# Entry loads of each stage moved into the stage before it, and the product keys folded inside the mixer scan

## The edit

Every stage but the first two gets an entry: the tiles of its weights (and in three cases of its first tokens), which are taken while the stage before it still runs, and loaded there. To make room for this, stages take their SBUF alternately from the left and from the right end. The constant fills move with them. The second meeting of a stage is gone. The folding of the keys leaves the product-key stage: four pieces are computed in chunks 4 to 7 of the mixer scan, each with 8 matmuls and one copy on ScalarE, stored to HBM and loaded again in layer 1. The diagonals of the first block of the state-space scan are made by GpSimd in the stage before, not by ScalarE; that scan's last pair is weighed by VectorE instead of GpSimd, and its `dt` tile becomes four tiles. The core of the diff, with blank lines dropped:

```diff
-    def __init__(self, nc, tag, slots=1):
-        self.nc, self.tag, self.scope, self.nums = nc, tag, ExitStack(), []
+    def __init__(self, nc, tag, slots=1, side="left"):
+        self.nc, self.tag, self.scope, self.nums, self.side = nc, tag, ExitStack(), [], side
         self.slots = [Slot(self, n) for n in range(slots)]
     def sb(self, name, shape, dt=F32):
-        return self.scope.enter_context(self.nc.sbuf_tensor(f"{self.tag}_{name}", shape, dt))
+        return self.scope.enter_context(self.nc.sbuf_tensor(f"{self.tag}_{name}", shape, dt, side=self.side))
...
+class Folding:
+    PIECES, FIRST = 4, 4
+    def __init__(self, chip, st):
+        self.chip, self.io, self.wk_out = chip, chip.io, chip.dr["wk"]
+        self.wq, self.keys, self.wk = st.sb("fold_wq", [P, NH, P]), st.sb("fold_keys", [P, NH, NK]), st.sb("fold_wk", [P, NH * NK])
+        self.loaded, self.folded, self.copied = st.mark("fold_loaded", 2 * DMA), st.mark("folded"), st.mark("fold_copied")
+        self.stored = st.mark("fold_stored", DMA)
+    def piece(self, c):
+        return c - self.FIRST if 0 <= c - self.FIRST < self.PIECES else None
+    def sync(self, S, c):
+        done, coming = self.piece(c), self.piece(c + 1)
+        if done is not None:
+            S.wait_ge(*self.copied.at(done))
+            S.dma_start(self.wk_out[:, done * NH * NK:(done + 1) * NH * NK], self.wk[:, :]).then_inc(self.stored.sem, DMA)
+        if coming is not None:
+            kt, half = coming // 2, coming % 2
+            heads = slice(half * NH, (half + 1) * NH)
+            S.dma_start(self.wq[:, :, :], self.io["L1_ffn_w_q"].rearrange("(g p) n -> p g n", p=P)[:, heads, kt * P:(kt + 1) * P]
+                        ).then_inc(self.loaded.sem, DMA)
+            S.dma_start(self.keys[:, :, :], self.io["keysT"][:, heads, :]).then_inc(self.loaded.sem, DMA)
+    def tensor(self, T_, c, context):
+        n = self.piece(c)
+        if n is None:
+            return
+        T_.wait_ge(*self.loaded.at(n))
+        T_.wait_ge(*context.copied.at(c - 1))
+        for q in range(NH):
+            m = T_.matmul(self.chip.bank[1][:, q * NK:(q + 1) * NK], self.wq[:, q, :], self.keys[:, q, :], start=True, stop=True)
+        m.then_inc(self.folded.sem, 1)
+        T_.wait_ge(*self.copied.at(n))
+    def scalar(self, A, c):
+        n = self.piece(c)
+        if n is None:
+            return
+        A.wait_ge(*self.folded.at(n))
+        if n:
+            A.wait_ge(*self.stored.at(n - 1))
+        A.copy(self.wk[:, :], self.chip.bank[1][:, :]).then_inc(self.copied.sem, 1)
...
+class Layer0Entry:
+    def __init__(self, chip, host):
+        self.io = chip.io
+        self.st = Stage(chip.nc, "l0", side="right")
+        sb, FB = self.st.sb, F // P
...
+    def fill_vector(self, V):
+        V.memset(self.lb[:, :], 0.0).then_inc(self.lb_cleared.sem, 1)
+        V.memset(self.am[:, :, :], 0.0)
+        self.attention.fill_vector(V)
...
+        S.wait_ge(*self.lb_cleared.at(0))
...
+    context, folding, rest = Context(chip, st), Folding(chip, st), Layer0Entry(chip, st)
...
+            if c == 2:
+                rest.load(S)
+            folding.sync(S, c)
         S.wait_ge(*context.stored.at(B - 1))
         store(S, CHUNKS - 1)
         for n in range(2):
             S.wait_ge(*stored[n].at(CHUNKS // 2 - 1))
+        S.wait_ge(*rest.loaded.at(0))
+        S.wait_ge(*folding.stored.at(3))
...
+            if t % CH == 1:
+                folding.tensor(T_, t // CH, context)
...
+            if t % CH == 3:
+                folding.scalar(A, t // CH)
...
     def vector(V):
+        rest.fill_vector(V)
...
+            if n == 4:
+                inputs.load(S)
+            if n == 8:
+                for b in range(4):
+                    S.wait_ge(*at.stored[b].at(0))
+                    inputs.load_tokens(S, b)
         for b in range(B - 5, B):
             S.wait_ge(*at.stored[b % 5].at(b // 5))
+        S.wait_ge(*inputs.loaded.at(0))
...
-    at.fill_gpsimd(G)
-    V.memset(lb[:, :], 0.0).then_inc(lb_cleared.sem, 1)
-    V.memset(am[:, :, :], 0.0)
-    at.fill_vector(V)
...
-    S.wait_ge(*weights.at(0))
-    st.meet()
...
+    def load_scan(S):
+        for b in range(2):
+            S.wait_ge(*st.slots[b].scan_stored.at(0))
+        for loads in scan.loads():
+            for tile, src in loads:
+                S.dma_start(tile, src).then_inc(scan.loaded.sem, DMA)
+            yield
...
+    scan.gpsimd(nc.gpsimd)
+    scan.scalar(nc.scalar)
+    scan.vector(nc.vector)
...
+    def loads(self):
+        each = [(s, g) for s in range(self.NS) for g in range(self.G)]
+        yield ([(flat(self.neg_a[:, :, :]), self.io["a_log4"]), (self.dpar[:, :], self.io["L1_attn_D_param"].rearrange("(j p) -> p j", p=P))]
+               + [(flat(self.bT[:, g, :, :]), self.dr["bT"][g]) for g in range(self.G)]
+               + [(flat(self.dxT[:, g, :, :]), self.dr["dxT"][g]) for g in range(self.G)])
+        for half in (each[:4], each[4:]):
+            yield [self.dt_of(self.dt, 0, s, g, 0) for s, g in half]
+        for half in (each[:4], each[4:]):
+            yield [self.c_of(self.c_all, 0, 0, s, g) for s, g in half]
+    def gpsimd(self, G):
+        G.wait_ge(*self.loaded.at(0))
+        NB = self.NS * self.NQ
+        for g in range(self.G):
+            for t in range(NT):
+                b = self.bT[:, g, t, 0:NB].rearrange("p (n s) -> p s n", s=self.NS)
+                for s in range(self.NS):
+                    G.tensor_tensor(self.diag[:, g, t, s, :, :], rep(self.chip.ident[:, :], 1, self.NQ), rep(b[:, s, :], 2, P), ALU.mult)
...
+            if u % 2 == 0 or (i, k, u) == (GROUPS - 1, BLOCKS - 1, UN - 1):
...
+        last = (UN // 2 - 1) % 4
+        c_there(V, GROUPS - 1, BLOCKS - 1, (BLOCKS - 1) % 2)
+        V.wait_ge(summed, four(GROUPS - 1, BLOCKS - 1, FOUR - 2))
+        V.wait_ge(scanned, GROUPS * JOBS)
+        V.tensor_tensor(ch[last][:, :, :, :, :].rearrange("p j g n t -> p j (g n t)"), h[last][:, :, :, :, :].rearrange("p j g n t -> p j (g n t)"),
+                        rep(whole(c_all[(BLOCKS - 1) % 2]), 1, 2), ALU.mult).then_inc(last_weighed, 1)
...
+                if i == 1 and k == 5:
+                    attention.load(S)
...
+            if n == 4:
+                keys.load(S)
+            if n == 8:
+                for b in range(2):
+                    S.wait_ge(*at.stored[b].at(0))
+                keys.load_tokens(S)
...
+    def load(self, S):
+        for tile, src in ((flat(self.wk[:, :, :]), self.dr["wk"]), (self.bg[:, :], self.io["L1_ffn_bn_gamma"].rearrange("(k p) -> p k", p=P)),
+                          (self.bb[:, :], self.io["L1_ffn_bn_beta"].rearrange("(k p) -> p k", p=P)),
+                          (self.down[:, :, :, :], self.io["downT"].rearrange("(k p) (j e) -> p k j e", p=P, e=P))):
+            S.dma_start(tile, src).then_inc(self.loaded.sem, DMA)
+    def tokens(self, a, n):
+        return a.rearrange("b t c -> (b t) c")[bass.ds(n * P, P), :]
+    def load_tokens(self, S):
+        for n in range(self.AHEAD):
+            S.dma_start(self.x[n][:, :], self.tokens(self.dr["x3"], n)).then_inc(self.loaded.sem, DMA)
...
-        S.dma_start(wq[:, :, :], io["L1_ffn_w_q"].rearrange("(g p) n -> p g n", p=P)).then_inc(keys_loaded.sem, DMA)
-        S.dma_start(keys[:, :, :], io["keysT"]).then_inc(keys_loaded.sem, DMA)
-        for n in range(3):
-            load_x(n)
-        S.dma_start(bg[:, :], io["L1_ffn_bn_gamma"].rearrange("(k p) -> p k", p=P)).then_inc(norms_loaded.sem, DMA)
-        S.dma_start(bb[:, :], io["L1_ffn_bn_beta"].rearrange("(k p) -> p k", p=P)).then_inc(norms_loaded.sem, DMA)
-        S.dma_start(down[:, :, :, :], io["downT"].rearrange("(k p) (j e) -> p k j e", p=P, e=P)).then_inc(tables_loaded.sem, DMA)
-        S.dma_start(up[:, :, :], io["upT"]).then_inc(tables_loaded.sem, DMA)
+        S.dma_start(up[:, :, :], io["upT"]).then_inc(up_loaded.sem, DMA)
...
-        T_.wait_ge(*keys_loaded.at(0))
-        for kt in range(KC):
-            for half in range(2):
-                fold(half, kt)
...
-        for kt in range(KC):
-            for half in range(2):
-                V.wait_ge(*folded.at(0, kt * 2 + half + 1))
-                V.tensor_copy(wk[:, kt, half * 512:(half + 1) * 512], bank[3 + kt * 2 + half][:, :]).then_inc(fold_copied.sem, 1)
...
```

More of the change, by code:

```diff
@@ L1679, in layer0_rest, with __init__, load, load_tokens @@
     st.end()
-def ssm_inputs(chip):
-    nc, io, dr, bank = chip.nc, chip.io, chip.dr, chip.bank
[L1686 to L1691, removed]
+    return inputs
+class SsmInputsEntry:
+    def __init__(self, chip, host):
+        self.io, self.dr = chip.io, chip.dr
+        self.st = Stage(chip.nc, "si", 4)
+        sb = self.st.sb
+        self.nw, self.win = sb("nw", [P, KC]), sb("win", [P, KC, 2 * INNER])
+        self.cw, self.cb, self.db = sb("cw", [P, IB, KW]), sb("cb", [P, IB]), sb("db", [P, IB])
+        self.wdt, self.wbc = sb("wdt", [P, IB, INNER]), sb("wbc", [P, IB, 2 * N])
```

(105 more changed lines are left out.)

267 lines of the change are left out of this document (150 added, 117 removed).

## The program it belongs to

```python
x = x + L0_attn(layernorm(x))              # scan over 256 tokens, 16 heads with a 16x16 state each, group norm, gate
x = x + L0_xattn(layernorm(x), ctx, ctx)   # causal cross attention, 16 heads of 16
x = x + L0_ffn(layernorm(x))               # 8 LoRA experts, top 1
x = x + L1_attn(layernorm(x))              # state-space scan, 512 channels x 64 states
x = x + L1_xattn(layernorm(x), ctx, ctx)
x = x + L1_ffn(layernorm(x))               # product keys, below

# L1_ffn: batch norm over all 4096 tokens, then
q = (xn @ w_q.T).reshape(b, s, 2, NH, KD)            # 2 halves x 8 heads x 128
sim = einsum('pbnhd,hkpd->pbnhk', q, keys_p)         # 64 keys per half and head
scores, idx = top_k(sim, 8)                          # then the 8 best of 64 sums of pairs
hmid = sigmoid(sc) * gelu(inputs . down[indices])
out = hmid . up[indices]
```

## Where the time went without the edit

| | before |
|---|---|
| median of 3 runs | 6941.28 us (6938.4 to 6949.07) |
| profiled execution, span | 6935.4 us |
| TensorE (PE) busy | 5943.9 us (86%) |
| VectorE (DVE) busy | 5661.9 us (82%) |
| ScalarE (ACT) busy | 3428.7 us (49%) |
| GpSimd (POOL) busy | 3360.6 us (48%) |
| mixer scan | about 245 to 1268 us |
| rest of layer 0 | about 1268 to 2172 us |
| inputs of the state-space scan | about 2172 to 2557 us |
| state-space scan | about 2557 to 4946 us |
| layer 1 cross attention | about 4946 to 5558 us |
| product keys | 5558 to 6935 us |

### One profiled run, no edit

How to read it: one execution, slowest core, us unless ns; L and a number is a source line. 1 busy time by engine, 2 the same in 40 slices (tenths; PEclk the granted TensorE clock), 3 DMA queues, 4 the chain that set the end, 5 groups by cost and what they waited for, 6 DMA issues and landing times. The chain is left out here.

```text
span 6935.4 us, 178610 instructions
## 1 busy us (share of the span) xinstructions
PE 5943.9 (86%) x76196; PEld 4332.4 (62%) x76196; DVE 5661.9 (82%) x10282; ACT 3428.7 (49%) x7490; POOL 3360.6 (48%) x1395
## 2 busy tenths in 40 slices
PE   5466656589997979999999999999788879999999
PEld 4455555477776755555555555555466568888888
DVE  8899999555554869999999999999666667888786
ACT  4333333233331458888888888878355512222221
POOL 1133333211110119999999999999522122232222
PEclk8777777799998999999999999999899989999999
DMA  2221111211111340112112121111111010000000
GB/s 90 73 51 49 45 41 46 72 33 33 33 31 61 128 136 24 45 37 67 42 40 48 37 57 46 45 39 36 54 53 54 29 72 8 8 8 10 8 8 6
DMA packets 385826, 312.44 MB, mean 45 GB/s; under 512 B 169443, under 2 KB 354790, under 8 KB 384646
## 3 DMA queue, kind: packets, MB, share of 16 engines
q1 hardware_dynamic: 382566, 300.75, 15.0%
q10 hardware_dynamic: 2464, 0.26, 0.0%
HBM read 193.93 MB, written 106.95 MB: 43 GB/s over the span
## 5 line engine op out<-in xcount | busy, mean ns | idle before, releaser
L2095 POOL TENSOR_TENSOR ss_ch<-ss_h,ss_c_all 128x2048 f32<-128x2048 f32 x512 | 2330.5, 4624 | 140.2 <-DVE ss_h L2121 130.3
L2121 DVE TENSOR_TENSOR_SCAN ss_h<-ss_decay,banks 128x1024 f32<-128x1024 f32 x1024 | 2256.2, 2266 | 80.8 <-PE banks L2014 80.0
L2014 PE MATMUL banks<-ss_diag,ss_dxT 128*32 128x256 f32 x32768 | 1969.7, 381 | 47.1 <-ACT ss_diag L2064 29.6
L2014 PEld LDWEIGHTS banks<-ss_diag,ss_dxT 128*32 128x32 f32 x32768 | 1007.5, 110 | 829.5 <-DVE ss_h L2121 197.3
L2073 ACT ACTIVATE ss_decay<-ss_dt,ss_neg_a 128x510 f32<-128x510 f32 x2048 | 1358.2, 710 | 250.8 <-DVE ss_h L2121 250.8
L630 PE MATMUL banks<-ms_rprod,ident 128*128 128x128 f32 x2048 | 465.6, 399 | 429.0 <-POOL ms_rprod L721 429.0
L2408 POOL TENSOR_TENSOR pk_blockhot<-pk_onehot,pk_parts 128x2048 bf16<-128x2048 bf16 x96 | 345.4, 3626 | 934.6 <-DVE pk_parts L2649 934.6
L2064 ACT ACTIVATE ss_diag<-ident,ss_bT 128x128 f32<-128x128 f32 x2048 | 694.7, 387 | 192.4 <-PE banks L2014 184.3
L630 PEld LDWEIGHTS banks<-ms_rprod,ident 128*128 128x128 f32 x2048 | 431.7, 258 | 457.5 <-POOL ms_rprod L721 391.5
L721 POOL TENSOR_TENSOR ms_rprod<-ms_S,ms_R 128x512 f32<-128x512 f32 x256 | 324.8, 1269 | 755.1 <-DVE ms_prod L740 753.2
L2021 PE MATMUL banks<-ss_ch,ss_stacked 128*32 128x256 f32 x8192 | 635.4, 382 | 47.2 <-POOL ss_ch L2095 46.9
(11 more groups left out here) (315 smaller groups left out, 9633.7 us busy)
## 6 DMA issues: line engine op xcount, KB each, us to landing
ss_c_all<-keep_cn SPq DMA_DIRECT2D x512, 64.0 KB, 2.2
ss_dt<-keep_dt SPq DMA_DIRECT2D x256, 128.0 KB, 4.0
keep_v<-ms_cx_values SPq DMA_DIRECT2D x32, 512.0 KB, 2.8
l_va<-keep_v SPq DMA_DIRECT2D x32, 512.0 KB, 4.1
l_kf<-keep_k SPq DMA_DIRECT2D x32, 256.0 KB, 3.3
keep_x<-l_x SPq DMA_DIRECT2D x32, 256.0 KB, 2.1
keep_xc<-si_xc SPq DMA_DIRECT2D x16, 512.0 KB, 3.9
keep_zs<-si_zs SPq DMA_DIRECT2D x16, 512.0 KB, 4.8
```

Of the source, the lines that this page charges most:

```text
L2014: m = T_.matmul(inp[u % 2][s * CB:(s + 1) * CB, g, :, t * P:(t + 1) * P], inputs[i % 2][0][:, g, t, u * CB:(u + 1) * CB], diag[slot][:, g, ...
L2095: G_.tensor_tensor(ch[u // 2 % 4][:, :, :, :, :].rearrange("p j g n t -> p j (g n t)"), h[u // 2 % 4][:, :, :, :, :].rearrange("p j g n t ...
L2121: V.tensor_tensor_scan(whole(h[u // 2 % 4][:, u % 2, :, :, :]), whole(decay[u % 4]), whole(inp[u % 2]), 0.0, ALU.mult, ALU.add).then_inc(s ...
```

## Measured

Faster: a run takes 1.2% less time than it did.

| | before | after |
|---|---|---|
| median of 4 runs each, same chip | 6943.82 us (6938.4 to 6949.07) | 6860.4 us (6854.07 to 6861.62) |
| ratio after / before | | 0.9878 [0.9866, 0.989] |
| profiled execution, span | 6935.4 us | 6859.8 us |
| PE / DVE busy | 5943.9 / 5661.9 us | 5949.1 / 5668.2 us |
| ACT / POOL busy | 3428.7 / 3360.6 us | 3421.5 / 3368.6 us |

The kernel is 83 us faster, 1.2%, where 70 us were forecast. No engine's busy time changed by more than 8 us, so the gain is idle time. The timeline, cut at the same instructions in both traces, says where it went; each row runs from the start of one instruction to the start of another, with start times taken to 0.1 us.

A forecast was written before the change was run, and what follows sets the result against it. Transfers were taken to bound the kernel at its stage borders, with no engine computing. Savings of 78.5 us at five borders, less 8 us added to the mixer scan, took 6941.3 to 6871 us, range 6850 to 6900.

The forecast's parts named there:

- The product keys' 21 us: Border into the product keys: load and folding take 9.23 + 13.93 us, perhaps 2 of it hidden; 21 us go.
- the folding in the mixer scan: Mixer scan's chain: four ScalarE copies, some 0.6 us each, possibly waiting for TensorE; 2 us a piece, 8 us added.
- the border into the state-space scan: Between scan inputs and state-space scan: transfers and ScalarE's diagonals fill 2557 to 2574 us; 14 us go.
- The other borders: Into layer 0, scan inputs, layer 1 and product keys: hidden loads and other border work save 17.5, 15, 11 and 21 us.
- nothing gives the gain back later: After the borders: the scans keep their pace, so none of the 78.5 us saved at borders is lost later.

## Looking back

### Why the prediction was right, and where it was not

The main cause: the kernel is faster because the loads at five stage borders, which had run while the engines stood idle, now run during the stage before, together with some work that had stood at the borders. By the timeline the borders shrank by 18.2, 17.0, 20.5, 11.4 and 21.4 us, 88.5 us in all, and the median fell by 83 us, from 6943.8 to 6860.4. 78.5 us had been forecast for the borders and 6871 us for the kernel, within 6850 to 6900. Not all of the 88.5 us is loads: ScalarE's first diagonals were 9.4 us, the folding matmuls some 13, the second meetings some 4, and weighing the last pair by VectorE 2; that leaves, as an estimate, some 60 us for the transfers.

- **The loads, not the meetings.** Put after the meeting again, with a second meeting behind them, layer 0's weight loads alone made that border 38.3 us instead of 20.7 and the kernel 6876.3 us; the state-space scan's loads and diagonals together cost 25 us at theirs, 4.8 us more than before the change, since all loads were waited for there. Four second meetings with nothing between them added some 4 us in all. At the borders into the scan inputs and into layer 1 no kernel put the loads back, so there the cause is read from the timeline alone.
- **The host stages do not feel the transfers.** The mixer scan took 1007.7 us without layer 0's loads and 1007.8 us with them; the scan inputs 348.9 us without the later loads and 348.9 us with them. The rest of layer 0 took 0.9 us more than before, but 0.7 us of that had come within its first 152 us, and the loads for the next stage are issued 309 us into it.
- **The product keys' 21 us** were right: with the keys folded there again the border took 21.4 us more, and the kernel 6878.6 us.
- **Mis-sized: the folding in the mixer scan**, forecast at 2 us a piece, 8 us in all. It cost nothing that the traces show, under 0.3 us. The copy of 0.58 us had been counted as if on the chain of the tokens, with a wait for TensorE before it; but TensorE was through before the copy was due (the matmuls of a piece took 1.9 us where 3 had been counted), and ScalarE idles some 2.6 us in each token, while VectorE does its part, and the copy fits there. Only with eight copies a piece did the scan grow, by 1.7 us a piece. A token also takes 3.8 us there, and not the 3.6 us of the forecast; nothing in the sum hangs on it.
- **Mis-sized: the border into the state-space scan**, forecast at 14 us; it gave 20.5 us. The forecast counted from 2557 us. The stage had by then loaded two small tables, computed with them and met again, from 2550.4 to 2555.1 us, and that has gone too. The other borders came in closer: 18.2, 17.0, 11.4 and 21.4 us against 17.5, 15, 11 and 21. Of the 20.5 us, ScalarE's first diagonals alone are 9.4: given back to ScalarE, they made the border that much longer.
- **The step that failed: "nothing gives the gain back later".** It was argued for the scans, where it holds (1007.8 and 2350.6 us, each within 0.6 us of before), but not for the stage between them. There GpSimd now lays the 32 diagonals, in 16 multiplications, beside VectorE's convolution, on which TensorE and the end of the stage wait. VectorE's SBUF-to-SBUF product took 700 ns instead of 350 and its sum 830 instead of 480: 3.1 us. TensorE then waited 5.0 us instead of 2.1 for the convolved values, its next 14 matmuls took 0.63 us instead of 0.38 at a granted clock of 0.62 instead of 1.00, and the loss became 6.1 us. With the same work done by ScalarE, or by GpSimd after the convolution, the loss is gone. So moving the diagonals earned 9.4 us and paid 6.1.

The borders, 10.0 us, and the folding, 8 us, were forecast too cautiously; the giveback, 6.1 us, was not forecast at all. So the errors partly cancelled: together they make 12 us, and the gain of 83 us is 13 us above the 70 us forecast. Either kind of error alone would have left the time within the range, at some 6877 or 6853 us, so the range is not luck. The rest of what the two traces give back, the stage's other 3.3 us and 2.5 us in the product keys, is no effect of the change that can be shown: two traces of the same changed kernel differ by 3.3 us ahead of the diagonals, and the product keys took 1341.4 to 1353.8 us over the changed kernel and all its variants. Why an execution falls on one level or another there stays open.

With the diagonals started one wait later, after the convolution, the kernel took 6850.6 us (6849.1 to 6851.2), 0.9866 [0.985, 0.9883] of the kernel before. The changed kernel took 6853.3 us (6850.2 to 6856.2) beside it; the 6.1 us are read from the traces, and the times alone don't settle them.

### What to carry to other kernels

Where a trace shows all transfer and no engine at a stage border, move the weights and the first tokens into the stage before: the transfers cost that stage nothing in the stages looked at here, and each border fell by 11 to 21 us. Work is another matter: place it on an engine that waits in each round, and price it by that engine's gap, not by its own length. Before handing setup work to an idle GpSimd, look whether VectorE sets the pace at that time with SBUF-to-SBUF instructions; if so, start it later.

### What the runs showed of the hardware

- GpSimd and VectorE slow each other. VectorE's instructions with SBUF operands took 700 instead of 350 ns and 830 instead of 480 ns; GpSimd's multiplications took 0.79 us each (12.63 us for 16) instead of 0.60 (9.66 us); VectorE's copy from PSUM, 0.41 us, did not change. The Trainium skill, page "SBUF — State Buffer", section "Who interferes with whom", says that a VectorE instruction of the copy or tensor-scalar kind in a two-port mode shares a port with GpSimd, that one with two SBUF inputs contends with a GpSimd instruction that reads SBUF, and that one with at most one SBUF input outside these modes does not contend: by that, the trace agrees on which instructions suffer, the sum with its two SBUF inputs and not the copy from PSUM. The trace does not name the mode of the product; it only shows that this product, from SBUF, takes 0.35 us where one of the same size that reads PSUM takes 0.47 us. The same section of the Trainium skill also says that the later one is blocked for the whole instruction of the other. VectorE's product for the last pair of the scan fits that: it began 2.1 us before GpSimd's instruction ended and took 2.15 us after it, about what it is estimated to take alone (2.3 us). The steady 350 ns on the short instructions, less than one GpSimd instruction of 790 ns, neither show it nor rule it out.
- A delay of 3.1 us on VectorE was doubled by TensorE's clock: the wait before TensorE's matmuls grew with it from 2.1 to 5.0 us, and the granted clock over the 9 us behind it was 0.62, a mix of both levels (1.2 and 2.4 GHz), instead of 1.00, with 14 matmuls at some 0.63 us instead of 0.38.
- Transfers beside compute were free in the two stages where they were taken away. The Trainium skill, page "SBUF — State Buffer", section "SBUF: two separate sides", says that engine ports and DMA ports don't contend; the two kernels with later loads agree, 1007.7 against 1007.8 us and 348.9 against 348.9 us.
- A meeting of all engines with nothing to wait for took 0.4 to 1.3 us, in one trace, at borders that scatter by up to 2 us. A border at which everything lies ready still took 4.5 us here, from the last addition to the first statistics of the next stage.
- The same instructions of the scan inputs' stage lay on three levels in 13 traces, 4.8 us apart in all; two traces of one kernel lay 3.3 us apart. A stage total of a single trace therefore doesn't settle 5 us; a comparison instruction by instruction does.
